# A state-space block and a mixed FFN on one core: the first sequence's FFN sum moved behind a gate, B rows loaded ahead of C rows, bank release changed

## What was changed

- The FFN sum of job 0 (steps fo0, fo1, fo2) goes from units 39 and 40 to unit 41 on TensorE, behind the gate of the third sequence's first half (y0, at unit 40); the steps that use it (fo, bt, store, and x1b of job 1) go two units later. Its result is kept in the input's buffer of sequence 0, and no longer in hs1.
- Steps g0 and g1 of jobs 0 and 1 go one unit later on TensorE.
- For the next sequence, the B rows of a pair are loaded one pair ahead, waiting only for the drive that read the old ones; the C rows wait for the product as before.
- The bias addition of job 2 (x1b, GpSimd) goes from the last sequence's scans to behind all of them. Job 2's x1 and x1b live in the input's buffer of sequence 1.
- Eight zero products behind unit 50 and two ahead of the last transposes (tr2 of job 4) are left out.
- A bank that step bt held is taken on the semaphore of its result (res_ok); VectorE no longer waits for its own result to hand the bank back.

```diff
@@ -56,11 +56,11 @@
 EARLY = {
     "PE": {0: [("dt1", 0)], 4: [("cols2", 0)], 5: [("tr1", 2)], 9: [("tr1", 3)],
            10: [("hot", 8)], 11: [("hot", 8)], 12: [("bias", 0)], 13: [("z0", 1), ("z1", 1)],
-           39: [("fo0", 0)], 40: [("fo1", 0), ("fo2", 0)], 41: [("bt", 0)]},
-    "DVE": {42: [("bt", 0)]},
+           41: [("fo0", 0), ("fo1", 0), ("fo2", 0)], 43: [("bt", 0)]},
+    "DVE": {44: [("bt", 0)]},
     "ACT": {0: [("tr1", 1)], 1: [("sp1", 0)], 3: [("u", 1)], 4: [("cols2", 0)], 5: [("tr1", 2), ("diag", 0)], 9: [("tr1", 3)], 11: [("xres", 0)],
-            12: [("bias", 0)], 13: [("e2h", 0)], 14: [("z", 1)], 16: [("xres", 1)], 33: [("xres", 2)], 40: [("fo", 0)], 48: [("xres", 3)]},
-    "POOL": {2: [("wdt1", 0)], 43: [("x1b", 1)]}, "SP": {42: [("store", 0)]},
+            12: [("bias", 0)], 13: [("e2h", 0)], 14: [("z", 1)], 16: [("xres", 1)], 33: [("xres", 2)], 42: [("fo", 0)], 48: [("xres", 3)]},
+    "POOL": {2: [("wdt1", 0)], 45: [("x1b", 1)]}, "SP": {44: [("store", 0)]},
 }
 MOVED = [(s, 0) for s in ("fo0", "fo1", "fo2", "bt", "fo", "store")] + [("x1b", 1), ("y0", 0)]
 
@@ -75,7 +75,7 @@
 
 
 FFN = {
-    "PE": {3: ["wo"], 8: ["tr2"], 10: ["s0", "s1"], 11: ["g0", "g1"], 13: ["eu0", "eu1"], 16: ["fo0", "fo1", "fo2"], 21: ["bt"]},
+    "PE": {3: ["wo"], 8: ["tr2"], 10: ["s0", "s1"], 12: ["g0", "g1"], 13: ["eu0", "eu1"], 16: ["fo0", "fo1", "fo2"], 21: ["bt"]},
     "ACT": {5: ["wo"], 7: ["xn2"], 8: ["tr2"], 10: ["s"], 12: ["g"], 14: ["eu"], 17: ["fo"]},
     "DVE": {-8: ["y0"], 0: ["y1"], 5: ["ln2"], 22: ["bt"]},
     "POOL": {6: ["fac2"], 8: ["x1b"], 14: ["hs"]},
@@ -84,23 +84,23 @@
 
 
 TAIL = {
-    "PE": {1: [("wo", 2)], 2: [("hot", 8), ("bt", 1)], 4: [("tr2", 2)], 5: [("s0", 2), ("s1", 2)], 6: [("g0", 2), ("g1", 2)],
+    "PE": {1: [("wo", 2)], 2: [("bt", 1)], 4: [("tr2", 2)], 5: [("s0", 2), ("s1", 2)], 6: [("g0", 2), ("g1", 2)],
            8: [("eu0", 2), ("eu1", 2)], 9: [("wo", 3)], 10: [("fo0", 2)], 11: [("fo1", 2), ("fo2", 2)], 12: [("tr2", 3)],
            13: [("sh", 3)], 14: [("eh", 3), ("gh", 3)]},
     "ACT": {2: [("wo", 2)], 3: [("xn2", 2)], 4: [("tr2", 2)], 5: [("s", 2)], 7: [("g", 2)], 8: [("eu", 2)], 10: [("wo", 3)], 11: [("xn2", 3)],
             12: [("fo", 2), ("tr2", 3)], 13: [("silu", 3), ("sh", 3), ("gelu", 3)], 14: [("eh", 3), ("silu", 4)]},
     "DVE": {0: [("y1", 2)], 2: [("ln2", 2)], 3: [("bt", 1)], 4: [("y0", 3)], 8: [("y1", 3)], 10: [("ln2", 3)],
             12: [("y2", 3)], 15: [("gh", 3)]},
-    "POOL": {2: [("fac2", 2)], 7: [("x1b", 2)], 8: [("hs", 2)], 10: [("fac2", 3)]},
+    "POOL": {2: [("fac2", 2)], 8: [("hs", 2)], 10: [("fac2", 3)]},
     "SP": {4: [("store", 1)]},
 }
 
 LAST = {
-    "PE": [("acc", 3), ("wo", 4), ("fo0", 3), ("fo1", 3), ("fo2", 3), ("bt", 2), ("hot", 2), ("tr2", 4), ("hot", 4), ("sh", 4), ("gh", 4), ("eh", 4), ("bt", 3),
+    "PE": [("acc", 3), ("wo", 4), ("fo0", 3), ("fo1", 3), ("fo2", 3), ("bt", 2), ("tr2", 4), ("hot", 4), ("sh", 4), ("gh", 4), ("eh", 4), ("bt", 3),
            ("fo0", 4), ("fo1", 4), ("fo2", 4), ("bt", 4)],
     "ACT": [("wo", 4), ("fo", 3), ("tr2", 4), ("sh", 4), ("gelu", 4), ("eh", 4), ("fo", 4), ("store", 4)],
     "DVE": [("y3", 3), ("ln2", 4), ("xn2", 4), ("bt", 2), ("gh", 4), ("bt", 3), ("bt", 4)],
-    "POOL": [("fac2", 4), ("x1b", 3), ("x1b", 4)],
+    "POOL": [("x1b", 2), ("fac2", 4), ("x1b", 3), ("x1b", 4)],
     "SP": [("store", 2), ("store", 3), ("store", 4)],
 }
 
@@ -210,6 +210,13 @@
              if item[0] in steps for name in steps[item[0]]]
     names = [item for item in names if item not in spare]
     return {name: u for u, name in enumerate(names)}
+
+
+def releases(uses, u):
+
+    ring = sorted(uses, key=uses.get)
+    old = ring[u - BANKS]
+    return sum(ring[i][0] != "bt" for i in range(u % BANKS, u, BANKS)), old[1] if old[0] == "bt" else None
 
 
...
@@ -292,8 +299,9 @@
         tap_row = small[0:1, :, :].rearrange("o i t -> o (i t)")
         xn = [hs1[:, b].rearrange("p (c d) -> p c d", c=CH) for b in range(2)]
         xn += [he[:, CH * b:CH * b + CH] for b in range(2)]
-        fo = [xin[:, 2].rearrange("p c d -> p (c d)") if j == LATE - 1 else hs1[:, 0] for j in range(JOBS)]
+        fo = [xin[:, j].rearrange("p c d -> p (c d)") if j in (0, LATE - 1) else hs1[:, 0] for j in range(JOBS)]
...
+        x1_of, x1b_of = ([xin[:, 1] if j == LATE - 1 else v[:, :, :] for j in range(JOBS)] for v in (x1, x1b))
 
 
         yacc = ps("yacc", [128, T])
@@ -406,20 +414,26 @@
                 sp.dma_start(bcbc[:, 2 * p:2 * p + 2, k, :],
                              bc_scratch[b, k, 2 * p:2 * p + 2].partition_broadcast(128)).then_inc((b_in, c_in)[k][p], 16)
 
-            def load_bc(b, p):
-
-                if b >= 1:
-                    g = N * (b - 1) + PAIRS + p
-                    sp.wait_ge(drive_ok, drives(g))
-                    sp.wait_ge(hcp_ok if on_pool(g) else hc_ok, multiplied(g))
-                for k in range(2):
-                    rows_in(b, p, k)
+            def load_b(b, p):
+
+                sp.wait_ge(drive_ok, drives(N * (b - 1) + PAIRS + p))
+                rows_in(b, p, 0)
+
+            def load_c(b, p):
+
+                g = N * (b - 1) + PAIRS + p
+                sp.wait_ge(drive_ok, drives(g))
+                sp.wait_ge(hcp_ok if on_pool(g) else hc_ok, multiplied(g))
+                rows_in(b, p, 1)
 
             for item in order("SP"):
                 if item[0] == "unit":
                     b, hf, n0 = parts(item[1])[:3]
                     if hf == 1 and b < SEQS - 1:
-                        load_bc(b + 1, n0 // 2)
+                        p = n0 // 2
+                        for ahead in (0, 1) if p == 0 else (p + 1,) if p + 1 < PAIRS else ():
+                            load_b(b + 1, ahead)
+                        load_c(b + 1, p)
                 if item[0] == "bc_out":
                     b = item[1]
                     sp.wait_ge(small_ok, b + 2)
@@ -547,11 +561,11 @@
                     if j == 0:
                         pool.wait_ge(bias_ok, 1)
                     pool.wait_ge(x1_ok, j + 1)
-                    if 1 <= j <= LATE:
-                        pool.wait_ge(res_ok, j)
-                    if j == JOBS - 1:
+                    if j in (1, LATE):
+                        pool.wait_ge(res_ok, 1 if j == 1 else LATE - 1)
+                    if j in (LATE - 1, JOBS - 1):
                         pool.wait_ge(xn2_ok, chunks_to(j))
-                    tt(out=x1b[:, cs, :], in0=x1[:, cs, :], in1=bias_tok[:, :].unsqueeze(1).broadcast_to([128, len(chunks(j)), D]),
+                    tt(out=x1b_of[j][:, cs, :], in0=x1_of[j][:, cs, :], in1=bias_tok[:, :].unsqueeze(1).broadcast_to([128, len(chunks(j)), D]),
                        op=ALU.add).then_inc(x1b_ok, 1)
 
 
@@ -760,16 +774,16 @@
                         act.wait_ge(xT_ok, j)
                         act.wait_ge(hs_ok, 2 * j)
                     for c in chunks(j):
-                        fn(xn2[:, c, :], x1[:, c, :], ACT.Identity, scale=inv2[:, b, c:c + 1],
+                        fn(xn2[:, c, :], x1_of[j][:, c, :], ACT.Identity, scale=inv2[:, b, c:c + 1],
                            bias=shift2[:, b, c:c + 1]).then_inc(xn2_ok, 1)
                 elif s == "wo":
                     m, k = full(s, b)
                     cs = slice(chunks(b).start, chunks(b).stop)
                     act.wait_ge(stat2_ok, chunks_to(b))
-                    if 1 <= b <= LATE:
-                        act.wait_ge(x1b_ok, b)
+                    if b in (1, LATE):
+                        act.wait_ge(x1b_ok, 1 if b == 1 else LATE - 1)
                         act.wait_ge(xn2_ok, chunks_to(b - 1))
-                    fn(x1[:, cs, :].rearrange("p c d -> p (c d)"), m[:, tokens_of(b)], ACT.Identity).then_inc(x1_ok, 1)
+                    fn(x1_of[b][:, cs, :].rearrange("p c d -> p (c d)"), m[:, tokens_of(b)], ACT.Identity).then_inc(x1_ok, 1)
                     if b < JOBS - 1:
                         act.wait_ge(x1_ok, b + 1)
                         act.sem_inc(freed[k], 1)
@@ -842,7 +856,11 @@
                     return spare[step]
                 u = USES[step, b]
                 if u >= BANKS:
-                    pe.wait_ge(freed[u % BANKS], u // BANKS)
+                    count, job = releases(USES, u)
+                    if job is None:
+                        pe.wait_ge(freed[u % BANKS], count)
+                    else:
+                        pe.wait_ge(res_ok, job + 1)
                 return bank[u % BANKS]
 
             def taken(step, b):
@@ -1224,18 +1242,15 @@
                         dve.wait_ge(hs_ok, 2 * b + 2)
                         dve.sem_inc(freed[k], 1)
                 elif s == "bt":
-                    m, k = full(s, b)
+                    m = full(s, b)[0]
                     j, b = b, seq_of(b)
                     cs, at = slice(chunks(j).start, chunks(j).stop), tokens_of(j)
                     dve.wait_ge(x1b_ok, j + 1)
                     if b >= 2:
```

(5 more changed lines are left out.)

## What the kernel has to compute

```python
def mamba(x):                      # x: layer norm of the input
    xn = layernorm(x) * ln_g + ln_b
    u, z = split(xn @ W_in)
    u2 = silu(conv4(u) + conv_b)
    dt_lo, Bm, Cm = split(u2 @ W_xp)          # 8, 16, 16
    dt = softplus(dt_lo @ W_dt + b_dt)
    A = -exp(A_log)
    for t in range(512):           # 256 x 16 states
        h = exp(dt[t, :, None] * A) * h + (dt[t] * u2[t])[:, None] * Bm[t]
        y[t] = h @ Cm[t]
    y = (y + u2 * D_param) * silu(z)
    return x + res_scale * (y @ W_out)

def ffn(x):                        # x: layer norm of the stage before
    shared = (silu(x @ sw1 + sb1) * (x @ sw3 + sb3)) @ sw2 + sb2
    out = sum(gelu(x @ w1[e] + b1[e]) @ w2[e] + b2[e]
              for e in ((11 * tok + 7919 * k) % 8 for k in range(2)))
    return (shared + out / 2) / 2

x = x + mamba(layernorm(x))
x = x + ffn(layernorm(x))
```

## The kernel as it stood

| what | value |
|---|---|
| median of 3 runs | 269.09 us (268.72 to 269.56) |
| profiled execution: its time, span | 267.87 us, 266.1 us |
| TensorE busy | 243.5 us (92%) |
| VectorE busy | 236.0 us (89%) |
| GpSimd busy | 224.3 us (84%) |
| ScalarE busy | 206.3 us (78%) |
| VectorE busy from 28 to 246 us | 211.0 of 218 us |
| GpSimd busy from 28 to 246 us | 208.3 of 218 us |
| TensorE busy from 28 to 246 us | 205.4 of 218 us |
| VectorE busy after 246 us | 5.3 of 20.1 us |

### Profiler output for the unedited kernel

One profiled execution on the slowest core, in us unless ns is written; L12 is line 12 of the kernel. 1 busy time (PEld: TensorE's weight loads), 2 busy tenths in 40 slices (PEclk: granted clock), 3 DMA queues, 4 the chain that ended last, 5 costly groups with the idle time before them and its releaser, 6 DMA issues.

```text
span 266.1 us, 3227 instructions
## 1 busy us (share of the span) xinstructions
PE 243.5 (92%) x912; PEld 144.4 (54%) x912; DVE 236.0 (89%) x313; ACT 206.3 (78%) x353; POOL 224.3 (84%) x151
## 2 busy tenths in 40 slices
PE   5896999899999999679999999969999689988994
PEld 4682443347343454234544545425588368777993
DVE  3888899999999999989999997899999998999330
ACT  2359679999696959999897679999995799879152
POOL 5372999999999989999999996999979999996120
PEclk9999999999999999999999999999999999999999
DMA  6656998067986000479680004597931000000011
GB/s 142 171 137 216 354 387 316 12 206 205 354 249 250 1 0 10 168 253 346 195 305 0 0 10 155 164 284 273 313 119 34 5 1 2 0 0 2 2 39 39
DMA packets 25376, 38.06 MB, mean 143 GB/s; under 512 B 1727, under 2 KB 8692, under 8 KB 25358
## 3 DMA queue, kind: packets, MB, share of 16 engines
q1 hardware_dynamic: 25104, 37.72, 43.9%
q0 software_dynamic: 96, 0.07, 0.2%
q10 hardware_dynamic: 158, 0.07, 0.1%
HBM read 36.54 MB, written 1.31 MB: 142 GB/s over the span
## 4 chain that ended last, share of the span: by engine, by line
PE 36%; ACT 17%; POOL 17%; DVE 13%; issue 9%; DMA 6%; SPq 0%; ACTq 0%; POOLq 0%; DVEq 0%
PE yacc L867 15%; POOL drive L480 10%; DVE decay L1117 7%; ACT decay L597 6%; PE bank L921 5%; DMA bcbc<-bc_scratch 4%; POOL hcp L505 3%; ACT L636 2%; ACT L582 2%; PE bank L948 2%; DVE h_sb L1117 2%; PE bank L991 2%; DMA xin<-in_L_attn_x_dram 2%; ACT gz L617 1%; PE bank L1040 1%
## 5 line engine op out<-in xcount | busy, mean ns | idle before, releaser
L480 POOL TENSOR_TENSOR drive<-wdt,bcbc 128x1024 f32<-128x1024 f32 x63 | 147.5, 2364 | 8.2 <-DMA bcbc<-bc_scratch 4.6
L867 PE MATMUL yacc<-hc,ident 128*128 128x512 f32 (+1 forms) x240 | 90.7, 511 | 1.7 <-DVE yg L1086 1.7
L1117 DVE TENSOR_TENSOR_SCAN decay<-decay,drive 128x512 f32<-128x512 f32 x74 | 86.6, 1214 | 1.9 <-ACT decay L597 0.9
L597 ACT ACTIVATE decay<-dt,a_neg 128x512 f32<-128x512 f32 x96 | 61.8, 679 | 12.1 <-DVE hc L1146 7.5
L867 PEld LDWEIGHTS yacc<-hc,ident 128*128 128x128 f32 x240 | 44.3, 190 | 37.5 <-issue 29.7
L1146 DVE TENSOR_TENSOR hc<-decay,bcbc 128x1024 f32<-128x1024 f32 x37 | 45.3, 1224 | 1.1
L505 POOL TENSOR_TENSOR hcp<-h_sb,bcbc 128x1024 f32<-128x1024 f32 x16 | 37.8, 2361 | 2.2 <-DVE h_sb L1117 1.6
L602 ACT ACTIVATE decay<-dt,a_neg 128x256 f32<-128x256 f32 x64 | 26.6, 462 | 8.0 <-DVE hc L1146 5.8
L1117 DVE TENSOR_TENSOR_SCAN h_sb<-decay,drive 128x512 f32<-128x512 f32 x26 | 30.3, 1206 | 0.9 <-POOL drive L480 0.9
L867 PE MATMUL yacc<-hcp,ident 128*128 128x512 f32 (+1 forms) x80 | 30.2, 509 | 0.3 <-POOL hcp L505 0.3
L582 ACT ACT_TABLE_LOAD x18 | 23.1, 1283 | 1.3
(11 more groups left out here) (163 smaller groups left out, 335.7 us busy)
## 6 DMA issues: line engine op xcount, KB each, us to landing
bcbc<-bc_scratch SPq DMA_DIRECT2D x64, 512.0 KB, 6.7
xin<-in_L_attn_x_dram SPq DMA_DIRECT2D x8, 128.0 KB, 3.9
w_e<-in_L_ffn_w_dram SPq DMA_DIRECT2D x2, 512.0 KB
out_dram<-res SPq DMA_DIRECT2D x6, 128.0 KB, 2.4
w_s<-in_L_ffn_sw_dram SPq DMA_DIRECT2D x3, 128.0 KB
w_in<-in_L_attn_W_in_dram SPq DMA_DIRECT2D x1, 256.0 KB, 4.5
bc_scratch<-small SPq DMA_DIRECT2D x4, 64.0 KB, 1.6
out_dram<-res SPq DMA_DIRECT2D x3, 64.0 KB, 2.1
```

The source lines that it names most:

```text
L480: ins = nc.gpsimd.tensor_tensor(out=by_state(drive[:, g % DRIVES], states), in0=wdt[:, b % 2, hf, t0:t0 + size].unsqueeze(1).broadcast_to( ...
L597: fn(kept(r), dt[:, b % 2, hf, :], ACT.Exp, scale=a_neg[:, hf, n:n + 1]).then_inc(decay_ok, 1)
L867: ins = mm(y, ident[:, :], by_state(product(g), states)[:, i], start=(first and i == 0), stop=(last and i == states - 1))
L1117: v.tensor_tensor_scan(hs_row[k], kept(r), drive[:, g % DRIVES, k], 0.0, ALU.mult, ALU.add).then_inc(scan_ok, 1)
```

## Timing with the edit

| | before | after |
|---|---|---|
| median | 269.09 us (267.70 to 270.04, 7 runs) | 267.44 us (267.14 to 268.45, 7 runs) |
| profiled execution, its span | 267.87 us, 266.1 us | 267.20 us, 265.4 us |

What follows compares the result with a forecast made beforehand. VectorE was taken to bound the kernel from 28 to 246 us, GpSimd and TensorE close behind. Gains of 1.29 + 0.56 + 0.49 + 0.25 + 0.45 = 3.0 us off 269.1 gave 266.1 us, 8 in 10 between 264.3 and 268.3.

Steps and rivals of the forecast that it cites:

- The gate wait of 1.29 us: VectorE's wait for yacc at the third sequence's gate; forecast to go with the FFN sum behind the gate, worth 1.29 us.
- VectorE's wait of 0.56 us for its own result: VectorE waiting for its own result to release a bank; forecast to go with the new bank release, worth 0.56 us.
- The wait of 0.49 us for the norm of job 2: VectorE's wait for that norm; forecast to go as TensorE comes early enough with g0 and g1 later, worth 0.49 us.
- TensorE's stall of 2.03 us: TensorE idle ahead of g0 and g1 because ScalarE has not emptied the bank; forecast to shrink one unit later.
- The relief of GpSimd, 2.6 us: B-row wait of 1.37 us and bias addition of 1.27 us leave GpSimd's stretch; forecast mostly slack, 0.25 us counted.
- Two zero products in the last chain, 0.45 us: Two zero products standing in the last chain; forecast to shorten it by 0.45 us when left out.
- The eight others: The other eight zero products, some 1.8 us, forecast to lie where VectorE is not held by them.
- The strongest way to the other side: Moved sum and bank wait delay TensorE until VectorE waits for product buffers, about 270 us; slower was given 0.07.
- the bank wait: Job 1's second FFN step (s1) waiting for the moved sum's bank; forecast at most 2.03 us, hidden by three product buffers.

## Looking back

### Why the prediction had the direction and half of the size

**The measured outcome and its cause.** The change made the kernel 1.5 us faster (ratio 0.9944, interval 0.9920 to 0.9968), where 3.0 us were forecast. Most of what won was the relief of GpSimd between the last pair of B rows and the end of the scans; the rest, 0.45 us by the profiles, is two zero products fewer in the last chain. In the kernel before, GpSimd works from 195.0 to 243.8 us without a pause, and VectorE and TensorE end right behind it. Either piece of relief gives most of the gain by itself: loading the B rows ahead, alone, gave a ratio of 0.9953, and moving the bias addition behind the scans, with the new bank release but nothing else, 0.9962. The counter-test, the B rows landing 1.5 us later, made the last result 1.57 us later in the trace and the time 0.54% longer. Two more profiles show the same one to one without a change to any load: where GpSimd's drive for the last pair started 0.32 us later than in before, the scans ended 0.29 us later, and where it started 0.71 us later, 0.65 us. The two gains do not add up: with everything but the early B rows the ratio was 0.9954, which the intervals do not tell from 0.9944. The moved FFN sum won nothing (1.0014 alone), and the change without it reached 0.9881 (0.9835 to 0.9927, six executions), 3.2 us under the kernel before.

**The gate wait of 1.29 us, which should go with the sum moved behind it: failed.** The wait went, the time did not follow. ScalarE is busy without a pause there, with the norm, decays, two table loads of 1.28 us and two softplus rows, and it sets when the next decay is ready. With the sum moved alone VectorE passed the gate 1.2 us sooner and then waited 1.71 us for that decay (1.89 us in the first profile of the whole change). The wait had been slack in front of a later engine. What was left of the lead went in waits of 0.4 to 0.8 us for decays, drives and TensorE near 192 and 199 us: at the gate near 191 us the kernel with only the sum moved was level with before (163.36 and 163.32 us behind the first scan).

**VectorE's wait of 0.56 us for its own result: failed the same way.** With the new bank release and the sum in its old place, the 0.56 us for the result became 0.56 us for the same decay, and the gate near 191 us came no sooner (163.31 and 163.32 us).

**The wait of 0.49 us for the norm of job 2, which should go as TensorE's stall of 2.03 us goes: failed in the whole change, and held without the moved sum.** The stall went, but the moved sum's 3.4 us of matmuls and a new gap of 2.16 us came into the same stretch, and VectorE waited 0.65 us for that norm instead of 0.49 us. With the sum put back ahead of the gate and steps g0 and g1 still one unit later, VectorE did not wait for that norm at all. The later g0 and g1 alone were not run, so what they are worth in time is not shown.

**The relief of GpSimd, 2.6 us, taken as slack except for 0.25 us: this is the term that was too small.** The profile before shows VectorE waiting for drives only 0.45 us in all near 232 and 237 us, but those are tips of a chain without slack. Of the lead from the B rows GpSimd gave 0.82 us back at 210.9 us (1.63 us in the whole change), where it waits for a scan. The bias addition of 1.27 us stood behind that point: without it GpSimd's last product started 1.11 us sooner, and the scans ended 0.90 us sooner. In the whole change the wait at the last gate fell from 2.39 to 2.06 us. The forecast also priced both from one execution, which at 267.87 us was 1.2 us quicker than the median. In the profiled executions the B rows alone brought 0.45 us, by the timed ones 1.3 us (0.5 to 2.0 us). Two things can carry the difference, and the runs show both. Landings differ between executions, and a later one costs one to one. And slower executions have the lower clock: on each of the three chips of the experiments the executions of the kernel before with a mean granted clock of 0.987 or more had a median 1.0 to 1.5 us under that of the others (on one of them 267.87 us over eleven against 269.34 us over eighteen); the profiled one had 0.998. Which of the two it is stays open, as none of the slower executions was profiled.

**Two zero products in the last chain, 0.45 us: right for the chain.** The chain from the last norm to the end was 9.81 us for 10.26 us. In the timed executions it does not stand out: with all ten zero products out alone the ratio was 0.9987 (0.9954 to 1.0020). The eight others cost nothing: at the next two gates behind them the kernel without them is level with before within 0.01 us (179.86 and 193.90 us behind the first scan, before 179.85 and 193.90 us).

**The strongest way to the other side, the moved sum holding TensorE up: half right.** Its price, about 270 us (1.29 and 2.03 us on top of 266.1 us are 269.4 us), was not reached, and of the bank wait named with it nothing shows: s0 and s1 ran without a stall at 174.86 us. The moved sum did hold time back, not over the product buffers but over the gap that it left. Where the sum had been, TensorE had nothing to do for 2.16 us, and in one profiled execution of the changed kernel the granted clock was 0.81 and 0.84 from 160 to 170 us, in part the lower level of 1.2 GHz. The dt matmuls took 3.09 us for 1.98, ScalarE then waited 1.29 us for s0, and the scans ended 1.43 us later than in an execution of the same program in which the clock stayed at 1.00 behind a gap of 2.17 us. The Trainium skill (TensorE: Matmul & The Clock Gate, the part on the clock gate) says that the hardware judges TensorE's activity in a rhythm of its own, not tied to the program; the two executions agree, with 0.81 against 1.00 behind the same gap. Filling the gap with nine zero products kept the clock up there and took the wait for s0 down to 0.27 us, but in its profile the clock was lower at 210 to 220 us (0.87 and 0.78), behind another stall of 2.0 us, and cost 1.7 us at the next gate of the last sequence. An execution of the unfilled kernel had a fall at 205 to 215 us as well (0.76 and 0.90), so it is not shown that the filling moved it there. The ratio of the filled kernel, 0.9930, is not told from 0.9944.

So it is shown what a fall costs at either place. It is not shown that falls are all of the 0.6% between the change with and without the moved sum. The kernel with only the sum moved won nothing in a profile without a fall. And the profile of the change without the moved sum had falls too: those at 205 to 215 us (0.84 and 0.82) cost it nothing at the next gate, where the wait was 0.79 us, while behind 0.94 and 0.72 at 105 to 115 us it waited 1.06 us for a decay and came 0.6 us later to the gate near 163 us than before.

### What to carry to other kernels

A wait that ends on the critical engine is worth what the next wait behind it leaves: before pricing it, look at which engine makes the next operand and whether that engine has idle time of its own; here ScalarE had none and took 1.3 us back. Where a second engine works a long stretch without a pause and ends with the chain, work moved out of that stretch is worth more than the few tenths that others are seen to wait for it. Look also for that engine's own later waits: of 1.27 us taken away behind the last of them 0.90 us reached the end of the scans, of 1.37 us taken away ahead of it 0.46 us, each in one profiled execution. Work taken from TensorE leaves a hole, and the hole can cost clock where the next matmuls are needed at once. And before effects of 0.5% are priced from one profile, compare its time and its granted clock with those of the other executions.

### What the runs showed of the hardware

- The same program with the same gap on TensorE (2.16 and 2.17 us) had a granted clock of 0.81 and 0.84 over the 10 us around it in one execution and 1.00 in the other, and the first reached the end of the scans 1.43 us later (0.2 us of it from before the gap).
- With zero products in that gap the clock stayed at 1.00 there and was lower behind another stall 50 us later, where four matmuls of 512 columns took 3.68 us for 1.98 us. Without them, too, one execution had a fall in that region.
- A fall can also be free: at 205 to 215 us it was taken up by a stall of TensorE that shrank from 2.01 to 0.54 us in the kernel with the sum back, and to 0.65 us in one execution of the kernel after.
- The mean granted clock of an execution goes with its time: for the kernel before, on three chips, the median at a mean of 0.987 or more was 1.0 to 1.5 us under the median below that.
- Swapping the order of two loads in a pair of 512 KB each made the last B rows usable 1.5 us later, not a whole load's landing time (6.7 us in the median).
